# Gathers by rows of 128 edges instead of by tiles in a graph network: ring places from registers, arrivals passed on by SyncE

## The edit

A gather now fetches a row of edges and not a tile, 1563 in a pass. `tile_row` holds the window and the row of each tile in one number, and `need_row` the count of tiles that has to be done before half of the ring (8 slots) is free again. Since a tile's slot no longer follows from its number, TensorE loads that number into a register, computes the slot's address from it, and waits for the count `arrived` against a register. SyncE passes on the landings: for each slot in turn it waits for the gather's semaphore and raises `arrived`; after 8 rows it stages the next indices, waits for `need` tiles and frees the half by `free`. GpSimd waits for `staged` and `free` once in 8 gathers. The weighted sum uses a ring of 32 rows in the same storage. VectorE's loads of windows, each with a shift now, stand between its look-ups (`LOADED_AFTER`) instead of behind `hot_lo`. The indices of rows come straight from memory, and the 13 indirect DMAs that read sources by tile, before the first pass until now, follow it. The core of the diff:

```diff
+FULL = ROWS // TPI
+LEFT = ROWS - FULL * TPI
+HALVES = 2 * (FULL + 1)
+LAP = 2 * TPI
+LAPS = ROWS // LAP
...
-        USED = TPI
+        USED = HALF
 
...
+        def load_tiles(first, engine, n=HALF):
+            _, values = nc.values_load_multi_w_load_instructions(
+                tile_row[0:1, ds(first, n)], engines=(engine,), min_val=0, max_val=(WINS - 1) * WINDOW + T - WINS,
+                skip_runtime_bounds_check_because="a tile's window and row, by their making")
+            return list(values)
+        def window_of(tile):
+            return (tile >> (WINDOW.bit_length() - 1)).with_bounds(max_val=WINS - 1)
+        def row_of(tile):
+            return tile & (WINDOW - 1)
+        def slot_of(tile):
+            return tile & (TPI - 1)
...
+            def stage_half(h, half):
+                sp.dma_start(idx_now[:, h * HALF:(h + 1) * HALF], src_r[:, ds(half * HALF, HALF)]).then_inc(staged[h], 16)
+            def free_half(no, h, turn):
+                half = 2 * turn + h
+                need = sp.value_load(need_row[0:1, ds(half, 1)], min_val=HALF, max_val=T)
+                if no == LAYER_A:
+                    sp.wait_ge(kept[h], 32 * (turn + 1))
+                    stand_alone(sp)
+                sp.wait_ge(rows_used, USED + no * T + need)
                 sp.sem_inc(free, 1)
...
+            def relay_quad(no, q, turn, n):
+                for j in range(q * QUAD, q * QUAD + n):
+                    sp.wait_ge(row_in[j], gathers(no, j, turn))
+                    sp.sem_inc(arrived, 1)
+                if no == LAYER_A:
+                    sp.dma_start(x1_of[ds(turn * TPI + q * QUAD, n), :, :].rearrange("r e d -> e r d"),
+                                 slots[:, q * QUAD:q * QUAD + n, PW:ROW]).then_inc(kept[q // 2], 16)
+            def begin(no):
+                sp.wait_ge(rows_used, USED + no * T)
+                for h in range(2):
+                    stage_half(h, h)
+                    sp.sem_inc(free, 1)
+            def relay(no):
+                with sp.Fori(0, FULL) as i:
+                    for h in range(2):
+                        for q in range(2 * h, 2 * h + 2):
+                            relay_quad(no, q, i, QUAD)
+                        stage_half(h, 2 * i + h + 2)
+                        free_half(no, h, i)
+                for q in range(-(-LEFT // QUAD)):
+                    relay_quad(no, q, FULL, min(QUAD, LEFT - q * QUAD))
+                sp.sem_inc(arrived, SPARE)
...
                 store_g(0, b)
-            stage_ahead(1)
+                if b == LAST:
+                    sp.wait_ge(g_ready, 3)
...
+            def relay_quads(lap, quads):
+                for q in quads:
+                    sp.wait_ge(x1_in[q], 16 * (lap + 1))
+                    sp.sem_inc(arrived, QUAD)
+            def stream_lap(lap, last):
+                for h in range(LAP // HALF):
+                    if h + 1 < LAP // HALF:
+                        relay_quads(lap, range(2 * h + 2, 2 * h + 4))
+                    else:
+                        relay_quads(lap + 1, range(2))
+                    need = sp.value_load(need_row[0:1, ds(lap * (LAP // HALF) + h, 1)], min_val=HALF, max_val=T)
+                    sp.wait_ge(rows_used, USED + LAYER_B * T + need)
                     stand_alone(sp)
-                    load_quad(q, i + 1)
+                    for q in range(2 * h, 2 * h + 2):
+                        n = QUAD if not last else min(QUAD, LAP_LEFT - q * QUAD)
...
             pool.wait_ge(pairs_ready, 1)
+            gather_edges(edge_dst, g_dst, dst_in)
+            def gather_half(no, turn, h, table, wide, n):
+                pool.wait_ge(staged[h], 16 * (no * (FULL + 1) + turn + 1))
+                pool.wait_ge(free, no * HALVES + 2 * turn + h + 1)
+                stand_alone(pool)
+                for j in range(h * HALF, h * HALF + n):
+                    pool.indirect_dma_start(out=slots[:, j, 0:wide], out_offset=None, in_=table,
+                                            in_offset=bass.IndirectOffsetOnAxis(ap=idx_now[:, j:j + 1], axis=0)) \
+                        .then_inc(row_in[j], 16)
+            def gather_rows(no, table, wide):
+                with pool.Fori(0, FULL) as i:
+                    for h in range(2):
+                        gather_half(no, i, h, table, wide, HALF)
+                gather_half(no, FULL, 0, table, wide, HALF)
+                gather_half(no, FULL, 1, table, wide, LEFT - HALF)
+            gather_rows(0, x, D)
...
+            def wait_row(no, tile):
+                pe.wait_ge(arrived, row_of(tile) + (no * ARRIVALS + 1))
+            def rows_of(tile, wide):
+                of = rows[:, ds(slot_of(tile) * ROW, wide)]
+                pe.lower_ap(of)
+                return of
 
             def sum_tiles(no):
 
-                with pe.Fori(0, TURNS) as i:
-                    for t in range(TPI):
-                        q = (t % HALF) // QUAD
-                        if t % QUAD == 0:
-                            pe.wait_ge(added[q * QUAD + QUAD - 1], no * GROUPS + 2 * i + t // HALF + 1)
-                            pe.wait_ge(hot_ready, no * 2 * GROUPS + i * QUADS + t // QUAD + 1)
-                        pe.wait_ge(row_in[t], gathers(no, i))
-                        ins = pe.matmul(ps[q][:, (t % QUAD) * D:(t % QUAD + 1) * D], hot[:, t % HALF, :], row_of(t, D), start=True, stop=True)
-                        if t % QUAD == QUAD - 1:
-                            ins.then_inc(rows_used, QUAD)
+                with pe.Fori(0, GROUPS) as g:
+                    tiles = load_tiles(g * HALF, PE_E)
+                    for j in range(HALF):
+                        q = j // QUAD
+                        if j % QUAD == 0:
+                            pe.wait_ge(added[q * QUAD + QUAD - 1], no * GROUPS + g + 1)
+                            pe.wait_ge(hot_ready, no * 2 * GROUPS + g * 2 + q + 1)
+                        of = rows_of(tiles[j], D)
+                        wait_row(no, tiles[j])
+                        pe.matmul(ps[q][:, (j % QUAD) * D:(j % QUAD + 1) * D], hot[:, j, :], of, start=True,
+                                  stop=True).then_inc(rows_used, 1)
...
-            pe.wait_ge(info_in, 16)
             pe.matmul(den_ps, zeros[:, :], zeros[:, 0:HI], start=True, stop=False)
             with pe.Fori(0, TURNS) as i:
                 for h in range(2):
-                    windows = load_windows(i * TPI + h * HALF, PE_E)
+                    tiles = load_tiles(i * TPI + h * HALF, PE_E)
                     for j in range(h * PAIRS // 2, (h + 1) * PAIRS // 2):
                         pe.wait_ge(pos_ready, i * PAIRS + j + 1)
                         if j % 2 == 0:
                             pe.wait_ge(hot_t_ready, i * QUADS + j // 2 + 1)
                         for k in range(2):
                             t = 2 * j + k
+                            tile = tiles[t - h * HALF]
                             sums = ps[j % BANKS][:, k * PW:(k + 1) * PW]
                             pe.matmul(sums, hot_t[:, t // QUAD, (t % QUAD) * P:(t % QUAD + 1) * P],
-                                      q_rows[:, ds(windows[t - h * HALF] * PW, PW)], start=True, stop=False)
-                            pe.wait_ge(row_in[t], gathers(LAYER_A, i))
-                            ins = pe.matmul(sums, ident[:, :], row_of(t, PW), start=False, stop=True)
-                        ins.then_inc(rows_used, 2)
+                                      q_rows[:, ds(window_of(tile) * PW, PW)], start=True, stop=False)
+                            of = rows_of(tile, PW)
+                            wait_row(LAYER_A, tile)
...
             def sum_half(turn, h):
                 group = 2 * turn + h
...
-                        pe.wait_ge(x1_in[2 * h + j // QUAD], 16 * (turn + 1))
-                    pe.matmul(ps[j // 2][:, (j % 2) * D:(j % 2 + 1) * D], hot[:, j, :], row_of(h * HALF + j, D),
+                    wait_row(LAYER_B, tiles[j])
+                    pe.matmul(ps[j // 2][:, (j % 2) * D:(j % 2 + 1) * D], hot[:, j, :], rows[:, ds((tiles[j] & (LAP - 1)) * D, D)],
                               start=True, stop=True).then_inc(rows_used, 1)
 
...
-            def weights_of(s, group, lap, more):
+            def weights_of(s, group, lap, more, added_next=None):
 
                 here = slice(s * HALF, (s + 1) * HALF)
                 dve.wait_ge(hot_act, len(HOT_ACT) * (group + 1))
                 dve.wait_ge(hot_pool, len(HOT_POOL) * (group + 1))
                 dve.tensor_copy(rel_2[:, :, here], rel_both[:, :, ds(group * HALF, HALF)])
                 dve.wait_ge(looked_up, group + 1)
...
                     of = ps[4 + 2 * s + j // QUAD][:, (j % QUAD) * HI:(j % QUAD + 1) * HI]
                     ins = dve.scalar_tensor_tensor(chosen[:, j, :], iota_f[:, 0:HI], hi_t[:, ds(group * HALF + j, 1)], of,
                                                    ALU.is_equal, ALU.mult, accum_out=rden_e[:, s * HALF + j:s * HALF + j + 1])
```

(164 more changed lines are left out.)

29 lines of the change are left out of this document (12 added, 17 removed).

## What the kernel has to compute

```python
for l in range(3):
    agg = jax.ops.segment_sum(h[src], dst, num_segments=n)
    z = (1.0 + eps[l]) * h + agg
    h = jnp.maximum(z @ W1[l] + b1[l], 0.0) @ W2[l] + b2[l]
x = _layernorm(x + h)
hi, hj = x[src], x[dst]
e = leaky_relu(concatenate([hi, hj]) @ w) @ a
exp_e = jnp.exp(e)
denom = jax.ops.segment_sum(exp_e, src, num_segments=N)
out = jax.ops.segment_sum(hi * (exp_e / denom[src]), dst, num_segments=N)
x = _layernorm(x + out)
```

## Where the time went without the edit

| | before |
|---|---|
| median of 3 executions | 9988.07 us |
| the profiled execution: time, span | 9985.22 us, 9983.5 us |
| GpSimd (POOL) busy | 7308.8 us, 73% |
| TensorE (PE) busy | 6502.2 us, 65% |
| VectorE (DVE) busy | 4968.6 us, 50% |
| ScalarE (ACT) busy | 1514.3 us, 15% |
| chain that ended last | POOL 55%, issue 26%, DVE 6%, DMA 5%, PE 3% |
| mean granted TensorE clock | 0.636 of full speed |

### Its profile

How to read it: one execution, slowest core, us unless ns; L and a number is a source line. 1 busy time by engine, 2 the same in 40 slices (tenths; PEclk the granted TensorE clock), 3 DMA queues, 4 the chain that set the end, 5 groups by cost and what they waited for, 6 DMA issues and landing times.

```text
span 9983.5 us, 135511 instructions
## 1 busy us (share of the span) xinstructions
PE 6502.2 (65%) x28366; PEld 4846.0 (49%) x28367; DVE 4968.6 (50%) x15679; ACT 1514.3 (15%) x4582; POOL 7308.8 (73%) x7786
## 2 busy tenths in 40 slices
PE   4666666666666666666666666677777777766665
PEld 3434434443443434443444434466666666666664
DVE  3333333333333333343333333377777777788888
ACT  0000000010000000000000000022222222266667
POOL 6777777757777777757777777667777777677775
PEclk7555555565555555555555555598888888888887
DMA  3111111121111111121111111256666666644444
GB/s 87 53 53 53 53 53 53 53 65 53 53 53 53 53 53 53 53 71 53 53 53 53 53 53 53 60 171 183 182 182 181 183 182 181 167 123 123 122 123 120
DMA packets 948880, 915.97 MB, mean 92 GB/s; under 512 B 268320, under 2 KB 785291, under 8 KB 948806
## 3 DMA queue, kind: packets, MB, share of 16 engines
q0 software_dynamic: 253760, 548.48, 20.0%
q1 hardware_dynamic: 629652, 264.39, 9.4%
q10 hardware_dynamic: 65426, 102.64, 3.9%
HBM read 769.30 MB, written 143.80 MB: 91 GB/s over the span
## 4 chain that ended last, share of the span: by engine, by line
POOL 55%; issue 26%; DVE 6%; DMA 5%; PE 3%; ACT 2%; DVEq 2%; POOLq 1%; ACTq 0%; SPq 0%
POOL rows L638 55%; DVE agg L1274 2%; DMA rows<-table_g,idx_now 2%; DVE big L1513 2%; ACT hot L864 1%; DMA rows<-in_x,idx_now 1%; PE psum L971 1%; PE psum L1102 1%; DMA rows<-table_p,idx_now 1%; DVEq L400 1%; DMA x_of<-rows 1%; PE psum L984 1%; DMA table_g<-work 0%; POOLq L651 0%; ACT big L856 0%
## 5 line engine op out<-in xcount | busy, mean ns | idle before, releaser
L971 PE MATMUL psum<-rows,hot 128*128 128x128 f32 x9984 | 3902.6, 495 | 2356.6 <-DMA rows<-table_g,idx_now 1575.8
L971 PEld LDWEIGHTS psum<-rows,hot 128*128 128x128 f32 x9984 | 2498.7, 311 | 3760.4 <-issue 1723.8
L638 POOL DMA_INDIRECT rows<-table_g,idx_now x3328 | 3146.2, 945 | 1134.8 <-issue 1029.3
L1286 DVE TENSOR_TENSOR agg<-agg,psum 128x128 f32 x4992 | 1433.1, 287 | 4069.9 <-PE psum L971 3940.7
L638 POOL DMA_INDIRECT rows<-table_p,idx_now x1664 | 1601.5, 962 | 517.8 <-issue 510.8
L638 POOL DMA_INDIRECT rows<-in_x,idx_now x1664 | 1574.8, 946 | 507.2 <-issue 453.6
L1072 PE MATMUL psum<-rows,ident 128*128 128x129 f32 x3328 | 804.5, 328 | 485.2 <-DMA rows<-table_p,idx_now 478.9
L1102 PE MATMUL psum<-rows,hot 128*128 128x128 f32 x3328 | 629.1, 345 | 395.1 <-ACT hot L864 386.9
L1072 PEld LDWEIGHTS psum<-rows,ident 128*128 128x128 f32 x3328 | 589.7, 221 | 602.4 <-issue 384.9
L1257 DVE TENSOR_TENSOR hot<-psum,rel_both 128x512 f32<-128x512 f32 x1248 | 852.1, 683 | 0.2
L1069 PE MATMUL psum<-big,work 128*128 x3328 | 761.1, 315 | 77.6 <-ACT work L829 72.3
(11 more groups left out here) (159 smaller groups left out, 4162.3 us busy)
## 6 DMA issues: line engine op xcount, KB each, us to landing
x_of<-rows SPq DMA_DIRECT2D x416, 256.0 KB, 3.2
rows<-x_of SPq DMA_DIRECT2D x416, 256.0 KB, 2.8
rows<-table_g,idx_now POOLq DMA_INDIRECT x3328, 2.5
work<-rel_rows ACTq DMA_DIRECT2D x208, 256.0 KB, 3.8
big<-lo_rows ACTq DMA_DIRECT2D x208, 192.0 KB, 3.0
rows<-in_x,idx_now POOLq DMA_INDIRECT x1664, 2.5
rows<-table_p,idx_now POOLq DMA_INDIRECT x1664, 3.7
idx_now<-src_t SPq DMA_DIRECT2D x832, 4.0 KB
```

Source lines behind the costliest of these rows:

```text
L638: pool.indirect_dma_start(out=slots[:, slot, 0:wide], out_offset=None, in_=table, in_offset=bass.IndirectOffsetOnAxis(ap=idx_now[:, at:at ...
L971: ins = pe.matmul(ps[q][:, (t % QUAD) * D:(t % QUAD + 1) * D], hot[:, t % HALF, :], row_of(t, D), start=True, stop=True)
L1286: dve.tensor_tensor(to, to, ps[q][:, (j % QUAD) * D:(j % QUAD + 1) * D], ALU.add).then_inc(added[j], 1)
```

## Expected

GpSimd's back-to-back gathers were taken to bound the first four passes, a VectorE-ScalarE loop the weighted sum. 9988 − 507 (gathers) − 16 (source gathers) + 60 (score pass) + 20 (window loads) = 9545 us, 9430 to 9710 us in 8 cases of 10.

## Timing with the edit

Run time went down by 3.5%.

The new kernel takes 9632.03 us (median of 8 executions, 9630.09 to 9636.88) against 9987.31 us of before beside it: 0.9645 of the time, 95% interval 0.9635 to 0.9656, 355 us less.

The account below looks back on a forecast made before the run.

Parts of the forecast that it names:

- the number of gathers: First four passes: GpSimd issues gathers without pause, so their number sets these passes; 101 fewer in each save together 507 us.
- The source gathers moved behind the first pass: Ahead of the first pass: 13 source gathers move to where GpSimd waits for the tables, saving about 16 us more.
- SyncE's relay and TensorE's registers in the score pass: Score pass: rows reach TensorE in bursts; its 454.2 us of waiting must share shorter pass and register work; costs 60 us.
- The loads of windows on VectorE in the weighted sum: Weighted sum: four loads with shifts right before the weights, 0.1 us in each of 208 groups, about 20 us; 60 if 0.3 us.
- the loop to run from VectorE's weights through ScalarE's one-hots back to VectorE: Weighted sum: this loop was taken to run 4.31 us from weights to next copy, then the look-ups.

## Afterwards

### Why the prediction was right, and which of its terms were not

**The main cause is the number of gathers.** GpSimd issues gathers back to back in the first four passes, at about 1.25 us each, and nothing else ends these passes; 101 fewer in each made them shorter. On the page busy and idle time of the gathers fell by 519 us, about 9 us of it idle time between passes, where the prediction had 507 us from the rows of before, and their price stayed (943 ns busy in the layers against 945 ns). With 389 spare gathers added to the new kernel, into a tile that nobody reads, it took 10121.19 us and not 9632.03 us, 1.26 us for each, and the whole gain was gone. So the gain came neither from fewer waits on GpSimd nor from less other work.

**The source gathers moved behind the first pass: right in size, small.** The 13 gathers of sources that stood ahead of the first pass were to give 16 us by moving to a place where GpSimd waits. The first gather of rows starts at 69.8 us and not at 85.7 us, as predicted. A part goes again between the passes: from the last gather of the first pass to the first of the second it is 72.4 us instead of 69.3 us.

**SyncE's relay and TensorE's registers in the score pass: forecast to cost 60 us, cost about 6 us.** This pass lost 122 us of gather time out of the 128 us that its 101 gathers are worth. The prediction's step was that TensorE, getting its rows in bursts, would have to share its 454 us of waiting for rows with the new work. It did share them, and had enough: after, TensorE still waited 305.4 us for the relay in nearly the whole of this pass, and GpSimd's idle time at its gathers there was nearly all issue (432.8 of 461.8 us; 27.4 us went to waits for staged indices). A half of the ring that comes free is only needed when the other half's eight gathers, 10 us, are out, and that margin nearly always held.

**The loads of windows on VectorE in the weighted sum: forecast to cost 20 us, cost 110 us or more.** This is the term that failed. From the first fetch for the weighted sum to the end it takes 1419.0 us instead of 1268.8 us, 150 us more, of which the loads put back where they stood gave 110 us again. The prediction took the loop to run from VectorE's weights through ScalarE's one-hots back to VectorE, read from a copy on VectorE that the profile said was released by ScalarE, and it priced only the loads that stand right ahead of the weights, at 0.1 us a group, which no row shows. The trace of before had the price: a load of four windows takes 0.34 us there. And the profile names an engine for a wait by the semaphore that came last: by the code that copy waits for the one-hots of two groups earlier (`hot_act` starts two groups ahead), which were long done. VectorE had almost no time to spare: its own sequence is the loop, copy, look-ups, weights, eight additions, and every gap in it adds to every group. Three loads in a group, where there had been two, each opened a gap: copy to weights went from 1.68 us to 3.01 us, and the 0.69 us that were saved between the weights and the additions did not make up for it. A group took 6.60 us against 5.86 us, 152 us in 207 groups.

That this is the cause, and not TensorE's register work for the ring, two runs showed. With the loads put back behind the steps that build the one-hots of the look-up, the kernel took 9521.72 us, and the stretch 1307.7 us. With TensorE's loads, waits for rows and computed addresses left out instead (its matmuls read a fixed matrix), it took 9632.07 us: no change. Both together took 9518.84 us, no better than the first alone. TensorE's mean granted clock in this stretch fell too, from 0.86 to 0.77 of full speed, but that did not set the time: with those parts of TensorE's work left out its busy time there fell from 1070 to 920 us, at a granted clock of 0.78, and the time stayed. With two loads of four windows in place of the three, at the same place between the look-ups, the kernel took 9491.05 us, 0.9514 of before: what cost the time is not that place, but three loads instead of two, and loads of two windows, which take 0.53 us each.

**The sum.** Up to the first fetch for the weighted sum the profiled span is 516.6 us shorter, and from there on 150.2 us longer. The forecast of 9545 us had 463 us (507 + 16 − 60) and 20 us for the two. So it gave away 54 us in the first part, nearly all of it the 60 us for the score pass, and missed 130 us in the second. The two errors have opposite signs, and that one covered part of the other is luck. Of the 87 us by which the forecast fell short of the time, 77 us are these; the medians lie 11 us closer together (355 us) than the profiled executions (366 us), for which no run shows a reason.

**What stays open.** With the loads put back the last stretch is still 39 us longer than before. At the end of a turn of the loop, every second group, VectorE's idle time is 0.56 us and was 0.33 us, about 24 us of it in 103 turns; why the loop's end became slower wasn't tried. The gap ahead of the additions is about 0.04 us longer than before in every group, some 8 us; that this is the shift that now follows each load is not shown.

### What to carry to other kernels

Where an engine issues work back to back, count its issues: a pass of gathers costs their number times 1.25 us here, and dropping duplicates pays even if it needs registers, a relay and a coarser ring, as long as those have a margin (10 us for eight gathers) and stand on other engines. A register load is not free because it is not busy time: read its own length in the trace, load several values at once (four took 0.34 us here, two 0.53 us), and look at the gap behind it in the timeline. Before a loop is laid through several engines, add up the sequence of the fullest one with its gaps of issue; when that alone gives the period, the named releaser is not the cause.

### What the runs showed of the hardware that was not expected

A load of registers on VectorE takes time that depends on its form, and not as one would think: the trace records 0.53 us for a load of two values and 0.34 us for one of four. Between look-ups that start 0.24 us apart, the first moved the next one to 0.75 us and the second to 0.56 us. Replacing loads of two, two and four by two of four took a group from 6.60 us to 5.94 us ((9376.8 − 8212.3) us for 1568 additions), and the kernel to 9491.05 us. Why two values cost more than four, no run here shows. The Trainium skill, on its page "DMA: Bandwidth & Descriptors" in the section "Latency and other measured facts", gives `tensor_load` a floor of about 600 ns and says that the compiler unrolls it fourfold to spread it. If this instruction is meant, the traces differ: beside VectorE's loads, SyncE's of one value took 0.27 us (median of 185), and only TensorE's of eight, at 0.59 us (median of 195), come up to the figure.

A wait's releaser can be a wrong name: the same gaps ahead of VectorE's additions were put down to TensorE with the loads put back (89.9 us in 200 waits) and to issue when TensorE's work had been taken away as well (88.9 us in 197). The gap of 0.56 us ahead of the copy at the end of a turn is put down to ScalarE with the loads put back, and to issue with two loads of four.
